# A decoder layer on one core: scan, attention and routing in groups of four sequences; a handful of steps put elsewhere in the hand-written order of four engines

## The chip, the cores and the metric

One core of one Trainium2 chip runs the whole kernel. The metric is the device time of one launch in microseconds (us). Before the change, three runs took 1070.59, 1071.73 and 1072.76 us; the median is 1071.73 us.

## The reference

The input is 32 sequences of 128 tokens with 128 channels, all float32. Three sublayers follow each other, each with a residual and a layer norm behind it. `_ssm_scan` is a linear recurrence over time, `h[t] = a[t]*h[t-1] + b[t]`.

```python
# 1 state space layer, 256 inner channels, 16 states
xs, res = split(x @ W_in)
u = silu(causal_conv4(xs) + conv_b)
x_dbl = u @ W_x                                   # dt_rank, B, C
delta = softplus(x_dbl[..., :dt_rank] @ W_dt + b_dt)
hs = _ssm_scan(exp(delta[..., None] * A), delta[..., None] * Bm[:, :, None, :] * u[..., None])
y = (einsum('bldn,bln->bld', hs, Cm) + u * D) * silu(res)
x = _layernorm(x + y @ W_out)
# 2 attention, 16 heads of 8, rotary, causal; keys and values from ctx
q = apply_rope(x @ Wq.T); k = apply_rope(ctx @ Wk.T); v = ctx @ Wv.T
x = _layernorm(x + softmax(mask(q k^T / sqrt(8))) v @ Wo.T + bo)
# 3 eight experts, two for each token by its largest logits
logits = x @ gate_w.T; routing_weights, selected = phi_routing(logits)
x = _layernorm(x + sum_e wte[:, e] * ((silu(x @ w1[e].T) * (x @ w3[e].T)) @ w2[e].T))
```

## The kernel before

The 32 sequences are worked on in G = 8 groups of S = 4; the loop counter is `m` (or `g`). One group has a scan part and an attention part. When all groups are done, a loop over 72 tiles computes the experts, and a last part adds and normalizes. The change touches only the eight groups, which fill the first 770 us.

Scan part: 256 channels times 16 states are cut into NU = 16 units, `k` = 0 to 15. For each unit TensorE spreads the inputs (`entries`, line 1366, matmuls of line 1386), ScalarE makes the decays (`decay`, line 649, four activations of line 654), VectorE runs the scan (`states`, line 914, instruction of line 924), and GpSimd multiplies the result by C (`times_c`, line 494, instruction of line 498); for unit 15 VectorE does that itself (`last_times_c`, line 926). Four finished units are then summed by TensorE into `y_ps` (`y_add`, line 1398, 32 matmuls of line 1408). I call these sums folds 0 to 3; fold 2 wants units 8 to 11, fold 3 wants unit 15 too.

Around units 12 to 15 the first half of the layer's output is normalized into `x1`, and what the attention needs is made from it: `x1_t` (transposes, line 1459), `x1_in` (ScalarE copies them to `x1T`, line 681), `queries` (matmuls of line 1468), `rope_q` (VectorE, line 969), `add_q` (line 975 on VectorE for the first half, line 501 on GpSimd for the second), `scores(g, 0, 0)` (line 1470). The scores also want `k_heads`, four masked copies of the keys by ScalarE (`own_k`, line 671), which may start behind fold 2. Then come fold 3, `gated` (VectorE), `scores(g, 0, 1)`, `maxima` (VectorE) and `exps` (ScalarE, line 685; one call is the exponentials of eight of a sequence's 16 heads), and this goes on for the four sequences until the attention part ends.

Group m's loop also carries work of its neighbours: `w` = m-1 (second norm, logits, ranks), `e` = m+1 (step sizes, `du_t` and `duT_out`, keys), `c` = m+2 (convolution, `res`, `res_out`, `silus`). `du_t(e, r, 6)` (line 1351, two halves r) transposes into bank 6, and `duT_out(e, r, 6)` (line 644) is ScalarE's copy out of it. Both halves use bank 6, so `du_t(e, 1, 6)` waits until `duT_out(e, 0, 6)` is done (`at(pe, "duT_sb", 2 * m + 1)`, lines 1359 and 1360).

At the end of a group, for each of four sequences t, `inverses_t` and `heads_v` (TensorE) give the attention output, `normed` (VectorE) scales it into `aoT`, and `second_out` (line 1524) multiplies by Wo and adds the residual. `second_stats`, `second_spread` and `second_norm` (VectorE) normalize the sum inside the next group's units 2 and 3. `scatter` (GpSimd, line 525) sends the rows of group m-2 to their experts, one transfer ahead of each `times_c` of units 0 to 7; it waits for `spots_out` (VectorE, line 1071).

The order is written out by hand: each engine has its own program, runs it strictly in order, and waits on semaphores with `at(engine, name, count)`. Two waits have their own meaning here: `rotq_sb` counts `rope_q`, `q_sb` counts `add_q`. PSUM has eight banks: `pair_a` (banks 0, 1), `pair_b` (2, 3), `y_ps` (4, 5), and banks 6 and 7.

## Time and profile before

| | |
|---|---|
| median of the runs shown | 1071.73 us |
| the profiled execution: its time, its span | 1072.76 us, 1071.0 us |
| TensorE matmuls | 944.1 us busy, 88% |
| VectorE | 683.6 us, 64% |
| ScalarE | 716.7 us, 67% |
| GpSimd | 567.9 us, 53% |
| mean granted clock of TensorE | 0.962 |

The page names the engines PE (TensorE), DVE (VectorE), ACT (ScalarE), POOL (GpSimd), and PEld for the loads of weights. The busy share of TensorE is high because of the expert loop behind 796 us. In the groups the engines hand work to each other, so the chain of waits and the timeline, not the shares, tell what a group lasts. A group takes some 90 us, and the trace repeats itself from one to the next; most rows below are of group 3, whose opening (from fold 2 to the first exponentials of the second half) lies between 360 and 377 us.

### The profile page before, as it was taken

What the parts mean: (1) busy time and instruction counts of PE and PEld (TensorE: products, weight loads), DVE (VectorE), ACT (ScalarE), POOL (GpSimd) and SP (SyncE); (2) the same over time, 40 slices, a digit from 0 to 9 for tenths busy, and PEclk for the clock granted to TensorE, in tenths of its full rate; (3) what the DMA queues carried; (4) which work ended last, traced back from release to release, by engine and by line L of the source; (5) the groups of instructions that cost most, each with busy time, mean ns of one, the idle gap of its engine ahead of it and who ended that gap; (6) DMA issues with size and microseconds to landing.
All of it is one profiled execution on the core that took longest, in us unless ns stands there. A gap on an engine that the chain in (4) does not pass through costs nothing.

```text
span 1071.0 us, 28079 instructions
## 1 busy us (share of the span) xinstructions
PE 944.1 (88%) x9703; PEld 537.3 (50%) x9704; DVE 683.6 (64%) x1379; ACT 716.7 (67%) x2212; POOL 567.9 (53%) x387
## 2 busy tenths in 40 slices
PE   6699999989899899998989879878739999999997
PEld 2344554454454455445545435543416666666662
DVE  1377787786777678677777867867535444444437
ACT  2577886986897788588779847756604444444446
POOL 2487368459729937954972984592232323223310
PEclk9899999999999999999999979988959999999999
DMA  4515105200700610340060051004221111111135
GB/s 120 123 38 139 31 2 110 62 12 28 143 14 21 138 31 18 78 98 10 16 149 12 20 116 27 12 12 158 97 63 35 40 44 40 44 40 44 40 110 156
DMA packets 69227, 66.69 MB, mean 62 GB/s; under 512 B 9728, under 2 KB 63104, under 8 KB 68736
## 3 DMA queue, kind: packets, MB, share of 16 engines
q1 hardware_dynamic: 63856, 55.59, 21.1%
q0 software_dynamic: 4352, 8.99, 2.3%
q8 instruction: 69, 1.13, 0.5%
q10 hardware_dynamic: 912, 0.67, 0.3%
q14 instruction: 38, 0.31, 0.1%
HBM read 49.09 MB, written 16.13 MB: 61 GB/s over the span
## 4 chain that ended last, share of the span: by engine, by line
PE 48%; issue 19%; POOL 13%; ACT 10%; DVE 9%; DMA 2%; SPq 0%; POOLq 0%; DVEq 0%; ACTq 0%
PE pair_a L1687 6%; PE pair_b L1688 6%; PE bank L1701 6%; ACT prob L695 6%; POOL xg L530 4%; POOL prob L498 4%; PE y_ps L1408 3%; PE y_ps L1693 3%; PE pair_b L1488 3%; PE bank L1305 2%; PE y_ps L1488 2%; PE bank L1499 2%; POOL hst L498 2%; DVE hst L924 2%; DVE prob L924 2%
## 5 line engine op out<-in xcount | busy, mean ns | idle before, releaser
L654 ACT ACTIVATE decays<-w,a_neg 128x256 f32<-128x256 f32 x512 | 220.5, 510 | 31.0 <-DVE hst L924 17.5
L569 POOL DMA_INDIRECT y<-aoT,dest x72 | 69.4, 963 | 173.9 <-DVE aoT L1235 169.6
L498 POOL TENSOR_TENSOR hst<-hst,c_rep 128x1024 f32<-128x1024 f32 x64 | 151.2, 2367 | 15.3 <-DVE hst L924 14.4
L498 POOL TENSOR_TENSOR prob<-prob,c_rep 128x1024 f32<-128x1024 f32 x56 | 132.2, 2365 | 7.3 <-DVE prob L924 6.5
L530 POOL DMA_INDIRECT xg<-x_all,pos x64 | 64.6, 1009 | 91.7 <-DVE pos L1074 80.5
L1194 DVE TENSOR_TENSOR zpos<-zabs,pair_b 128x512 f32<-128x512 f32 x74 | 51.0, 689 | 81.4 <-PE pair_b L1688 81.4
L924 DVE TENSOR_TENSOR_SCAN prob<-decays,pair_b 128x1024 f32<-128x1024 f32 x32 | 73.1, 2284 | 44.8 <-issue 29.3
L695 ACT ACTIVATE prob<-pair_b,nmax 128x128 f32<-128x128 f32 x256 | 90.2, 400 | 4.8 <-DVE nmax L982 4.8
L695 ACT ACTIVATE prob<-y_ps,nmax 128x128 f32<-128x128 f32 x256 | 90.6, 413 | 0.0
L1408 PE MATMUL y_ps<-hst,sum 128*32 128x256 f32 x512 | 69.8, 420 | 19.3 <-POOL prob L498 19.3
L490 POOL TENSOR_TENSOR w<-diag,b_tok 128x1024 f32<-128x1024 f32 x32 | 60.6, 1924 | 48.1 <-ACT b_tok L636 26.0
L1386 PE MATMUL pair_b<-w,du_tok 64*32 64x256 f32 x2048 | 72.6, 393 | 7.2 <-DVE prob L924 6.8
L1687 PE MATMUL pair_a<-w,qk 128*128 x148 | 77.7, 608 | 0.5 <-ACT qk L833 0.5
L924 DVE TENSOR_TENSOR_SCAN prob<-decays,pair_a 128x1024 f32<-128x1024 f32 x32 | 72.9, 2280 | 7.5 <-PE pair_a L1386 4.1
L924 DVE TENSOR_TENSOR_SCAN hst<-decays,pair_b 128x1024 f32<-128x1024 f32 x32 | 72.6, 2270 | 6.8 <-PE pair_b L1386 3.9
L850 ACT ACTIVATE decays<-y_ps 128x512 f32<-128x512 f32 x72 | 43.0, 597 | 50.4 <-PE y_ps L1693 50.4
L1688 PE MATMUL pair_b<-w,qk 128*128 x148 | 76.7, 600 | 0.0
L1701 PE MATMUL bank<-prob,decays 128*128 x576 | 76.1, 275 | 0.0
L1499 PE MATMUL bank<-ident,prob 128*128 128x128 f32 x512 | 70.7, 279 | 5.2 <-ACT pT L705 5.2
L837 ACT ACTIVATE zabs<-pair_a 128x512 f32<-128x512 f32 x74 | 44.2, 597 | 45.3 <-PE pair_a L1687 45.3
L1386 PE MATMUL pair_a<-w,du_tok 64*32 64x256 f32 x1792 | 62.9, 390 | 9.4 <-DVE hst L924 4.5
L1499 PEld LDWEIGHTS bank<-ident,prob 128*128 128x128 f32 x512 | 55.1, 141 | 31.3 <-issue 18.4
(287 smaller groups left out, 2157.7 us busy)
## 6 DMA issues: line engine op xcount, KB each, us to landing
w<-d_dram SPq DMA_DIRECT2D x64, 256.0 KB, 6.6
c_rep<-c_dram SPq DMA_DIRECT2D x64, 128.0 KB, 4.0
qk<-xg SPq DMA_DIRECT2D x79, 65.0 KB, 1.9
d_dram<-zpos SPq DMA_DIRECT2D x8, 512.0 KB, 3.2
xn<-in_x SPq DMA_DIRECT2D x8, 256.0 KB, 3.0
cn<-in_ctx SPq DMA_DIRECT2D x8, 256.0 KB, 3.2
mask_b<-in_mask SPq DMA_DIRECT2D x8, 256.0 KB, 3.1
w<-in_w1T SPq DMA_DIRECT2D x1, 2048.0 KB, 7.7
```

The source lines that it names most:

```text
L498: g_.tensor_tensor(by_state(ring(k)), by_state(ring(k)), c_rep[:, :, toks[r]].rearrange("p q (i t) -> p i q t", i=2), ALU.mult).then_inc(s ...
L530: pool.indirect_dma_start(xg[:, :], bass.IndirectOffsetOnAxis(ap=pos[:, t, k:k + 1], axis=0), x2_all[:, w * S + t, :], None).then_inc(s["s ...
L569: pool.indirect_dma_start(y2[:, :], bass.IndirectOffsetOnAxis(ap=dest[:, b:b + 1], axis=0), ys[:, b % 4, :], None).then_inc(s[f"y_out{b % ...
L654: last = A(by_state(decays[:, k % 2, :])[:, :, q, :], delta_rep[:, b, toks[r]].rearrange("p (i t) -> p i t", i=2), ACT.Exp, scale=a_neg[:, ...
L695: last = A(prob[:, t % 2, c, j, :], bank[2 + c][:, j * L:(j + 1) * L], ACT.Exp, bias=nmax[:, t % 2, h:h + 1], accum_out=den[:, t % 2, h:h ...
L924: v_.tensor_tensor_scan(ring(k), decays[:, k % 2, :], pair(k)[:, :, :].rearrange("p i c -> p (i c)"), 0.0, ALU.mult, ALU.add).then_inc(s[" ...
L1386: last = MM(pair(k)[32 * j:32 * j + 32, i, :].rearrange("p (q y t) -> p q y t", q=NQ, y=2)[:, :, y, :], du_tok[half, r, y, 32 * b:32 * b + ...
L1408: last = MM(y_ps[32 * i:32 * i + 32, r, h * HT:(h + 1) * HT].rearrange("p (i t) -> p i t", i=2), sum32[:, :], by_state(ring(4 * x + i))[:, ...
L1499: last = TR(bank[6 + c % 2][:, j * L:(j + 1) * L], prob[:, t % 2, c, j, :], ident[:, :])
L1687: MM(bank[b], xsT[:, b, :], w1[:, bass.ds(e, 1), :].rearrange("p a f -> p (a f)"), start=True, stop=True).then_inc(s["up_ps"], 1)
L1688: MM(bank[2 + b], xsT[:, b, :], w3[:, bass.ds(e, 1), :].rearrange("p a f -> p (a f)"), start=True, stop=True).then_inc(s["up_ps"], 1)
L1701: last = MM(bank[6][:, b * P:(b + 1) * P], gT[:, b, c, :], w2[:, bass.ds(e, 1), c, :].rearrange("p a d -> p (a d)"), start=(c == 0), stop= ...
```

## The change

Seven edits, all in the order or the place of steps:

1. `add_q(m, 0)` goes from VectorE (behind `rope_q(g, 0)`, ahead of `last_times_c`) to GpSimd, behind the last `times_c` and ahead of the wait for `hc_last`.
2. ScalarE: `res_out(c, 1)`, `x1_in(g, 0)`, `own_k(g, 0)` and `own_k(g, 1)` stand, in this order, in the loop at k == 14; `duT_out(e, 0, 6)` follows, then `own_k` 2 and 3, `duT_out(e, 1, 6)`, and only then `silus(c)`.
3. TensorE: `du_t(e, 1, 6)` goes from behind `scores(g, 0, 0)` into the loop at k == 15, ahead of `queries(g, 0)`.
4. TensorE: `entries(m, 2)` goes from ahead of `heads_v(g, S - 1)` to the loop of the next group, behind both `second_out`; its wait is now for `aoT_sb` of all four sequences.
5. `heads_v` of the last sequence writes bank 1 in place of bank 6; its wait for `route` comes along.
6. `second_out` of the first three sequences writes bank 6 in place of bank 7.
7. VectorE: `second_stats` is in two calls, sequences 0 to 2 ahead of `states(m, 2)`, sequence 3 behind it.

```diff
@@ POOL
+                add_q(m, 0)
                 if e is not None:
                     at(pool, "hc_last", m + 1)
@@ ACT
-                        if k == 13:
-                            res_out(c, 0)
+                        if k in (13, 14):
+                            res_out(c, k - 13)
...
-                own_k(g, 0)
-                own_k(g, 1)
-                if c is not None:
-                    res_out(c, 1)
+                    if k == 14:
+                        x1_in(g, 0)
+                        own_k(g, 0)
+                        own_k(g, 1)
+                if e is not None:
+                    duT_out(e, 0, 6)
                 own_k(g, 2)
-                x1_in(g, 0)
                 own_k(g, 3)
                 if e is not None:
-                    duT_out(e, 0, 6)
+                    duT_out(e, 1, 6)
                 if c is not None:
                     silus(c)
-                if e is not None:
-                    duT_out(e, 1, 6)
@@ DVE
+                    second_stats(w, range(S - 1))
                 for k in range(2, NU):
                     states(m, k)
                     if w is not None:
                         if k == 2:
-                            second_stats(w)
+                            second_stats(w, range(S - 1, S))
...
                 rope_q(g, 0)
-                add_q(g, 0)
                 last_times_c(g)
@@ PE
-                    at(pe, "aoT_sb", S * m - 1)
+                    at(pe, "aoT_sb", S * m)
                     at(pe, "rdenT_sb", m)
-                    at(pe, "route", 8 * (m - 2) + 6)
...
+                if t == S - 1 and g:
+                    at(pe, "route", 8 * (g - 1) + 6)
...
-                        last = MM(bank[values_bank(t)][32 * c:32 * c + 32, 0:L], v_block[:, t, 4 * c + j, :], pT_half[c // 2][:, c % 2, j, :],
+                        last = MM(bank[t % 2][32 * c:32 * c + 32, 0:L], v_block[:, t, 4 * c + j, :], pT_half[c // 2][:, c % 2, j, :],
...
-                b = bank[7]
+                b = bank[7 if S - 1 in ts else 6]
...
-                    if k + 1 < NU and (k > 1 or not m):
+                    if k + 1 < NU:
                         entries(m, k + 1)
...
-                        if k == 14:
-                            du_t(e, 0, 6)
+                        if k in (14, 15):
+                            du_t(e, k - 14, 6)
...
                 scores(g, 0, 0)
-                if e is not None:
-                    du_t(e, 1, 6)
                 y_add(g, 3)
...
                 inverses_t(g, S - 1)
-                if e is not None:
-                    entries(e, 2)
                 heads_v(g, S - 1)
```

The first place is TensorE at the opening of the attention part (group 0; the rows of the other groups read the same). `bank6<-ident,zabs` is `du_t`, `bank7<-ident,x1` is `x1_t`, the two with `aoT` are `queries`, the next two are `scores(g, 0, 0)`, `y_ps` is fold 3. Before:

```order
L1386 MATMUL pair_b<-w1,du_tok 32x4x64 x16
L1363 MATMUL bank6<-ident,zabs 128x128 x4
L1462 MATMUL bank7<-ident,x1 128x128 x2
L1468 MATMUL bank7<-aoT,wqT 128x256
L1468 MATMUL bank7<-aoT,wqrT 128x256
L1481 MATMUL pair_b<-mbias,identb 128x512 x2
L1488 MATMUL pair_b<-hst,qk 128x512 x2
L1363 MATMUL bank6<-ident,zabs 128x128 x4
L1408 MATMUL y_ps<-hst,sum32 32x256 x2
```

Changed:

```order
L1378 MATMUL pair_b<-w1,du_tok 32x4x64 x16
L1356 MATMUL bank6<-ident,zabs 128x128 x4
L1454 MATMUL bank7<-ident,x1 128x128 x2
L1356 MATMUL bank6<-ident,zabs 128x128 x4
L1460 MATMUL bank7<-aoT,wqT 128x256
L1460 MATMUL bank7<-aoT,wqrT 128x256
L1473 MATMUL pair_b<-mbias,identb 128x512 x2
L1480 MATMUL pair_b<-hst,qk 128x512 x2
L1400 MATMUL y_ps<-hst,sum32 32x256 x2
```

The second `du_t` has moved up past the scores and past the queries.

The second place is ScalarE at the same opening, from the decays of unit 15 to the table load of `silus`. `sres<-bank6` is `res_out(c, 1)`, `hst<-qk,own` is `own_k`, `aoT<-bank7` is `x1_in(g, 0)`, `du_tok<-bank6` is `duT_out`. Before:

```order
L654 ACTIVATE decays<-w3,a_neg 128x2x128 x4
L674 ACTIVATE hst<-qk,own 128x512 x2
L600 ACTIVATE sres<-bank6 128x512
L674 ACTIVATE hst<-qk,own 128x512
L683 ACTIVATE aoT<-bank7 128x256
L674 ACTIVATE hst<-qk,own 128x512
L647 ACTIVATE du_tok<-bank6 128x512
L603 ACT_TABLE_LOAD
```

Changed:

```order
L651 ACTIVATE decays<-w3,a_neg 128x2x128 x4
L597 ACTIVATE sres<-bank6 128x512
L680 ACTIVATE aoT<-bank7 128x256
L671 ACTIVATE hst<-qk,own 128x512 x2
L644 ACTIVATE du_tok<-bank6 128x512
L671 ACTIVATE hst<-qk,own 128x512 x2
L644 ACTIVATE du_tok<-bank6 128x512
L600 ACT_TABLE_LOAD
```

`x1_in` now stands ahead of all four `own_k`, and two of them stand between it and the first `duT_out`.

The third place is TensorE at the end of a group. `pair_a<-ident,rden_wide` is `inverses_t(g, 3)`, `pair_a<-w1,du_tok` is `entries` of unit 2 of the next group, `v_block` is `heads_v` (eight rows, two shown), `x1b` and `woT` are `second_out`, `w_dtl` is `low_steps`. Before:

```order
L1508 MATMUL pair_a<-ident,rden_wide 128x128
L1386 MATMUL pair_a<-w1,du_tok 32x4x64 x16
L1520 MATMUL bank6<-pT,v_block 32x128 x2
L1520 MATMUL bank6<-hst,v_block 32x128 x2
...
L1529 MATMUL bank7<-x1b,ident 128x384
L1531 MATMUL bank7<-woT,aoT 128x128 x3
L1529 MATMUL bank7<-x1b,ident 128x128
L1531 MATMUL bank7<-woT,aoT 128x128
L1322 MATMUL y_ps<-u,w_dtl 128x512 x2
```

Changed:

```order
L1500 MATMUL pair_a<-ident,rden_wide 128x128
L1514 MATMUL pair_a<-pT,v_block 32x128 x2
L1514 MATMUL pair_a<-hst,v_block 32x128 x2
...
L1523 MATMUL bank6<-x1b,ident 128x384
L1525 MATMUL bank6<-woT,aoT 128x128 x3
L1523 MATMUL bank7<-x1b,ident 128x128
L1525 MATMUL bank7<-woT,aoT 128x128
L1378 MATMUL pair_a<-w1,du_tok 32x4x64 x16
L1315 MATMUL y_ps<-u,w_dtl 128x512 x2
```

The entries of unit 2 have moved behind the last product of `second_out`, and the banks are others.

## Rows read from the trace of the kernel before

**Rows 1.** Waits, whole run: who waited for whom, us in total, times, longest.
```profile
POOL xg L530 <- DVE pos L1074: 80.5, 8, 19.8
```
**Rows 2.** Chain that ended last, group 3: start, length, what.
```profile
369.77 1.91 PE y_ps L1408 x32
...
376.67 1.87 ACT prob L695 x11
```
**Rows 3.** Timeline of ScalarE, opening of group 3: start, length, what, idle before.
```profile
362.34 1.34 ACT L674 ACTIVATE hst<-qk,own 128x512 f32<-128x512 f32 x2 [1.52 <-PE y_ps L1408]
...
365.18 0.38 ACT L683 ACTIVATE aoT<-bank 128x256 f32<-128x256 f32 x1 [0.41 <-PE bank L1462]
365.46 0.71 ACT L674 ACTIVATE hst<-qk,own 128x512 f32<-128x512 f32 x1
...
371.57 0.60 ACT L647 ACTIVATE du_tok<-bank 128x512 f32<-128x512 f32 x1
...
376.23 0.30 ACT L661 ACTIVATE lnv<-mv,eps_col 128x2 f32<-128x2 f32 x1 [1.27 <-DVE mv L957]
```
**Rows 4.** Timeline of TensorE, the same stretch.
```profile
364.76 0.38 PE L1462 MATMUL bank<-ident,x 128*128 128x128 f32 x2
365.62 0.70 PE L1468 MATMUL bank<-aoT,wqT 128*128 128x256 f32 x2 [0.47 <-ACT aoT L683]
...
368.06 1.13 PE L1488 MATMUL pair_b<-hst,qk 32*128 32x512 f32 x4 [0.57 <-DVE qk L977]
369.12 0.66 PE L1363 MATMUL bank<-ident,zabs 128*128 128x128 f32 x4
```
**Rows 5.** Timeline of VectorE, the same stretch.
```profile
366.79 0.76 DVE L972 TENSOR_TENSOR rotq<-bank,rope 128x256 f32<-128x256 f32 x2
367.58 0.42 DVE L977 TENSOR_TENSOR qk<-rotq 128x256 f32<-128x256 f32 x1
367.92 1.22 DVE L929 TENSOR_TENSOR prob<-prob,c_rep 128x1024 f32<-128x1024 f32 x1
```
**Rows 6.** Lines 907, 490 and 503: ns min/median/max, starts; then POOL's first L490.
```profile
L907 DVE TENSOR_TENSOR zabs<-zpos,u x2: 691/1538/2386, 33.6 to 34.2; 128x512 f32<-128x512 f32 x2
...
L490 POOL TENSOR_TENSOR w<-diag,b_tok x32: 1895/1902/2343, 33.8 to 648.8; 128x1024 f32<-128x1024 f32 x32
...
L503 POOL TENSOR_TENSOR qk<-rotq x8: 722/738/742, 114.7 to 744.3; 128x256 f32<-128x256 f32 x8
...
33.79 2.22 POOL L490 TENSOR_TENSOR w<-diag,b_tok 128x1024 f32<-128x1024 f32 x1 [26.03 <-ACT b_tok L636]
```
**Rows 7.** Stretches of group 4: engines' busy us, then granted clock, DMA.
```profile
448.00:452.00 4.00, 1.90 (x24) 1.07 (x28) 3.46 (x4) 2.71 (x7) 4.00 (x2) 0.83 0.70 182
452.00:456.00 4.00, 4.00 (x49) 1.53 (x42) 0.09 (x1) 2.54 (x4) 4.00 (x3) 0.74 1.03 209
```
**Rows 8.** Chain that ended last, group 7.
```profile
728.42 2.08 PE pair_b L1488 x4
730.49 3.62 PE y_ps L1408 x32
```
**Rows 9.** Timeline, end of group 0 and opening of group 1.
```profile
138.63 1.10 PE L1386 MATMUL pair_a<-w,du_tok 64*32 64x256 f32 x32 [0.41 <-issue]
138.72 0.67 DVE L997 COPY hst<-bank 128x512 f32<-128x512 f32 x1
...
147.97 2.38 POOL L498 TENSOR_TENSOR prob<-prob,c_rep 128x1024 f32<-128x1024 f32 x1 [1.50 <-DVE prob L924]
...
184.49 0.63 PE L1363 MATMUL bank<-ident,zabs 128*128 128x128 f32 x4 [0.64 <-ACT sres L600]
```
**Rows 10.** Timeline, start of group 4, and the end of group 7.
```profile
409.87 2.28 DVE L924 TENSOR_TENSOR_SCAN prob<-decays,pair_a 128x1024 f32<-128x1024 f32 x1
...
415.64 2.38 POOL L498 TENSOR_TENSOR prob<-prob,c_rep 128x1024 f32<-128x1024 f32 x1
...
768.38 0.89 DVE L1012 BATCH_NORM_STATS2 stats<-bank 128x6 f32<-128x128 f32 x4 [1.58 <-PE bank L1531]
```

More of the change, by code:

```diff
@@ L267, in pair @@
             return y_ps if k == 0 else (pair_a, pair_b)[k % 2]
-        def values_bank(t):
-            return 6 if t == S - 1 else t % 2
         def ring(k):
@@ L973, in rope_q @@
                        rope[:, i, :].unsqueeze(1).broadcast_to((P, 2, L)), ALU.mult).then_inc(s["rotq_sb"], 1)
-            def add_q(g, r):
-                at(dve, "rotq_sb", 4 * g + 2 * r + 2)
-                TT(qk[:, 0, toks[r]], rotq[:, 0, toks[r]], rotq[:, 1, toks[r]], ALU.add).then_inc(s["q_sb"], 1)
             def maxima(g, t, k):
@@ L1006, in normed, with second_stats @@
                 at(dve, "pv_ps", S * g + t + 1)
-                TT(aoT[:, t * L:(t + 1) * L], bank[values_bank(t)][:, 0:L], rdenT[:, t % 2], ALU.mult).then_inc(s["aoT_sb"], 1)
-            def second_stats(w):
-                at(dve, "wo_ps", 2 * w + 2)
-                for t in range(S):
-                    end = v_.bn_stats(stats2[:, t, :], bank[7][:, t * D:(t + 1) * D])
+                TT(aoT[:, t * L:(t + 1) * L], bank[t % 2][:, 0:L], rdenT[:, t % 2], ALU.mult).then_inc(s["aoT_sb"], 1)
+            def second_stats(w, ts):
+                at(dve, "wo_ps", 2 * w + (2 if S - 1 in ts else 1))
+                for t in ts:
+                    end = v_.bn_stats(stats2[:, t, :], bank[7 if t == S - 1 else 6][:, t * D:(t + 1) * D])
                 end.then_inc(s["ln2_stat"], 1)
             def second_spread(w):
-                at(dve, "ln2_stat", w + 1)
+                at(dve, "ln2_stat", 2 * w + 2)
                 for t in range(S):
@@ L1023, in second_norm @@
                 for t in range(S):
-                    v_.tensor_scalar(x2_all[:, w * S + t, 0:D], bank[7][:, t * D:(t + 1) * D], mv2[:, t, 0:1],
+                    v_.tensor_scalar(x2_all[:, w * S + t, 0:D], bank[7 if t == S - 1 else 6][:, t * D:(t + 1) * D], mv2[:, t, 0:1],
                                      rstd2[:, t:t + 1], ALU.subtract, ALU.mult).then_inc(s["x2_sb"], 1)
@@ L1152, in _ @@
             w = G - 1
-            second_stats(w)
+            second_stats(w, range(S - 1))
+            second_stats(w, range(S - 1, S))
             second_spread(w)
```

## The prediction

> **What bounds the kernel now.** I read the chain of waits first, then the timeline of one group, engine by engine, because no engine is busy all through a group. The experts' loop and the last part are untouched, so only the first 770 us count.
>
> A group has three stretches with different limits. From its start to fold 2 GpSimd sets the pace in groups 2 to 7: it waits once for `pos` (the eight waits of [rows 1], one a group's worth of scatters) and then runs scatters and products without a gap, while TensorE, VectorE and ScalarE have time to spare: unit 2 is scanned from 409.87 on and multiplied only at 415.64 [rows 10]. In groups 0 and 1 there is no scatter, and GpSimd waits for the scans, 1.50 us at one unit [rows 9].
>
> From fold 2 to the first exponentials of the second half (the opening) one thing follows the other: `x1_t` at 364.76, `x1_in` 365.18, `queries` 365.62, `rope_q` 366.79, `add_q` 367.58, scores 368.06, second `du_t` 369.12, fold 3 369.77, and exponentials from 376.67 [rows 2 to 5]. Nothing in that list but the `du_t` has room. Behind it ScalarE's exponentials carry the attention part, so whatever the opening loses, the group loses.
>
> **The opening, part by part.** I work through group 3 and then say where the other groups differ.
>
> *ScalarE's order and the second transpose.* In the kernel before, three `own_k` run from 362.34 on while ScalarE has to wait for `x1T` anyway [rows 3]. Changed, `x1_in` stands ahead of them and still starts at 365.18, since `x1_t` is issued where it was. The next instruction can start at 365.46; two `own_k` take 1.34 together [rows 3], which brings the first `duT_out` to 366.7, and with 0.60 for it to 367.3. TensorE meanwhile holds the second `du_t`, which wants that copy, and behind it in its queue stand `queries`, the scores and fold 3. It issues `du_t` at 367.35 and `queries` about 0.5 later, at 367.85 in place of 365.62 [rows 4]: 2.2 us late. `rope_q` began 1.17 behind `queries`, so it moves from 366.79 to 369.0. VectorE has nothing to put there, as `last_times_c` stands behind `rope_q`.
>
> *`add_q` on GpSimd.* From `rope_q`'s start to the scores 1.27 us pass now, 0.42 of them `add_q` on VectorE [rows 4, 5]. GpSimd takes 0.74 for the same sum [rows 6] and a few hundredths for one more handover, which alone makes 1.6. But `last_times_c` (1.22 us, both operands in SBUF) now starts at the very moment `add_q` does. The trace has one place where a VectorE product of two SBUF operands meets a GpSimd product: of the two `L907`, the first took 0.69; the second started at 34.2, inside GpSimd's first `L490` (33.79, 2.22 long), and took 2.39, ending half a microsecond behind that one's end. And the `L490` that had started under the first `L907` took 2.22 where the median is 1.90 [rows 6]. So each waited for the other, whoever came second. VectorE is first here (its next instruction starts as `rope_q` ends), so `add_q` waits for all but the first hundredths of 1.22; with part of its fixed cost beside the wait I take 1.0. Then `rope_q` to scores is 2.6, 1.35 more than now.
>
> The Trainium skill, SBUF — State Buffer, section "Who interferes with whom", says the same as a rule and for either order: a VectorE instruction with two SBUF inputs contends with a GpSimd instruction that reads SBUF, and the second to issue blocks until the first is through. By the rule the add costs 1.35; without it 0.35. The trace agrees at its only place. The rule speaks against this edit, which looks free if one counts only that VectorE loses 0.42.
>
> *What is gained.* The second `du_t` no longer lies between scores and fold 3: 369.12 to 369.77, 0.65 [rows 2, 4]. Fold 3 then starts 2.2 + 1.35 - 0.65 = 2.9 late. It does not have to wait for `last_times_c`, which ends at 371.0 while the scores end at 372.7. ScalarE stays hidden: from 365.2 on it has `x1_in`, four `own_k`, two `duT_out` and `silus`; three `own_k` more behind `x1_in` than now make 1.9, and it waited 1.27 for the second norm's statistics [rows 3], which come 2.9 later.
>
> Sum over groups, without the clock:
> - groups 2 to 6: 5 x 2.9 = 14.5.
> - groups 0 and 1: here `du_t` waited 0.64 for `res_out(c, 1)` [rows 9], which stood behind two `own_k` and is now ahead of them. So 2 x (2.9 - 0.65) = 4.5.
> - group 7 has no `du_t` and no `silus`: only the add, 1.35.
> Together 20.35.
>
> **The end of a group.** Entries of unit 2 took TensorE's time between `inverses_t` and `heads_v` (138.63, 1.10 long [rows 9]); `heads_v` could not have started there, since it also wants VectorE's last `pT` copy (138.72 to 139.39 [rows 9]). Now TensorE idles there and does the entries behind `second_out`. Unit 2's scan starts some 1.9 later, with 0.66 of statistics inside the gap; units 3 on are about 0.95 late. In group 1, where GpSimd waits for scans, this counts: +0.95. In groups 2 to 7 unit 2 had 5.8 us from the start of its scan to its product, of which the scan is 2.3 [rows 10]: 3.5 of cover, nothing lost; if that cover were gone it would be 0.95 each, 5.7. In group 7's end the four statistics of 0.89 [rows 10] shrink to one behind the last product: -0.55. The waits for `aoT` and `route` were met by then. Bounds for this part: -2 to +7; I take +0.4.
>
> **The clock.** TensorE's clock falls to half (1.2 GHz) in some openings. In group 4 TensorE worked 1.90 of 4 us and then had 0.83 and 0.74 of its clock [rows 7]; 4 x 0.17 + 4 x 0.26 = 1.7 us lost. In group 7 the scores took 2.08 and fold 3 3.62 [rows 8] against 1.13 and 1.91 [rows 2, 4]: 2.65 lost. Changed, every opening has two new gaps, from 365.1 to 367.35 and from 369.4 to 371.7; between `x1_t` and the scores TensorE works 2.2 of 6.9 us, less than in the stretch of group 4. I expect the fall in six of groups 0 to 6, at the mean of the two prices, 2.15, which is 12.9. Groups 4 to 6 pay about 1.6 each today, 4.8, so 8.1 more. Bounds: -4.8 if all of today's go and no new one comes, to 7 x 2.65 - 4.8 = 13.8.
>
> **The sum.** 20.35 + 0.4 + 8.1 = 28.9. Of the profiled execution, 1072.76 becomes 1101.6; it lay 1.03 above the median of the runs, so 1100.6 there. I say 1100.5.
>
> **Rivals.**
> 1. *The queue and the lock, no new fall of the clock.* +20.8, with today's falls where they are: 1092.5. For it: group 3's opening keeps the full clock today (fold 3 in 1.91 [rows 2]) although TensorE waits in it too [rows 4]. Against: the new gaps are over 2 us, twice in one opening.
> 2. *No lock between the two vector engines.* Eight times 1.0 less: 12.8 without the clock, 1084.5; with it 1092.6. For it: only one meeting is in the trace, at another pair of lines. Against: both its instructions were lengthened.
> 3. *The opening isn't late, and the kernel is faster.* The place is TensorE's wait at the second `du_t`. Were the first `duT_out` done by 365.1, `queries` would go where it does now, and the gains would stand alone: 0.65 in seven groups, 0.65 more in groups 0 and 1, 0.55 at the end and today's falls of groups 4 to 6, together 4.55 + 1.3 + 0.55 + 4.8 = 11.2, so 1060.5. It decides at that point: `duT_out` must end before `x1_t` does. Against it: its queue puts `x1_in` and two `own_k` ahead of it, and `x1_in` itself waits for `x1_t`.
> 4. *All is hidden.* The delay of the opening is made up by slack behind it. For it: GpSimd waits long for `pos`. Against: `pos` comes at the end of ScalarE's exponentials, not before. 1072.
>
> **How the numbers follow.** My forecast (queue, lock, clock) has 0.52 with its own range 1094 to 1110; rival 1 0.2; rival 2 0.18 (its two values alike); rival 3 0.05; rival 4 0.05. From 1084 to 1110 lies all but the 0.1 of rivals 3 and 4 and a little of rival 2 and of the top. A difference of 0.2%, 2.1 us, is about what measurement tells from none. Faster is rival 3, 0.05; same is most of rival 4, 0.04; slower the rest, 0.91.
>
> **What would show it.** In the profile after: TensorE's second `du_t` released by ScalarE's `du_tok` copy, with `queries` 2.2 later behind `x1_t` than now; ScalarE idle between `res_out` and `x1_in`; `add_q` on GpSimd at 1.7 to 1.8 us in the first halves and 0.74 in the second (0.74 in both would mean no lock); fold 3 at 3.6 us in most groups, with a granted clock under 0.8 around it; unit 2's scan nearly 2 later behind unit 1's; from `pos` to fold 2 the same length in groups 2 to 7. If `queries` starts as early as now, the main term is wrong.

## The result, and the profile after

The changed kernel takes 1101.59 us (median of 4 runs, 1100.39 to 1105.46), against 1071.81 of the kernel before, run beside it. The ratio is 1.027, with a 95% interval of 1.024 to 1.030: slower by 29.8 us. The forecast was 1100.5. The eleven executions of the changed kernel on record lie between 1094.46 and 1105.46 us, with a median of 1100.87 and mean granted clocks of 0.951 to 0.963, so the clock of TensorE does not cost the same in each; what follows is read from one of them. The profiled execution took 1100.28 us, its span is 1098.4, and its mean granted clock 0.955 (before: 1072.76, 1071.0 and 0.962).

From the page of the changed kernel come the row of busy times and, from its waits, the row that answers to [rows 1], with one that is new (who waited for whom, us in total, times, longest):

```profile
PE 951.8 (87%) x9703; PEld 539.7 (49%) x9704; DVE 680.6 (62%) x1371; ACT 717.0 (65%) x2212; POOL 581.6 (53%) x395
...
POOL qk L499 <- DVE rotq L968: 88.4, 15, 15.9
...
POOL xg L526 <- DVE pos L1066: 80.5, 8, 19.8
```

GpSimd still waits 80.5 us for `pos`; that the stretch behind it has kept its length is shown by the last rows of the table below. The new wait for `rotq` is only how long GpSimd stands ready for `add_q`; most of it cost nothing.

The opening of group 3, whose `x1_t` lies 12.4 us later in this trace, first on TensorE (start, length, line, operation, idle time before and what ended it). It answers to [rows 4]:

```profile
372.74 0.41 PE L1400 MATMUL y_ps<-hst,sum 128*32 128x256 f32 x2 [0.53 <-POOL prob L494]
...
377.18 0.38 PE L1454 MATMUL bank<-ident,x 128*128 128x128 f32 x2
...
379.83 0.63 PE L1356 MATMUL bank<-ident,zabs 128*128 128x128 f32 x4 [2.27 <-ACT du_tok L644]
380.29 0.60 PE L1460 MATMUL bank<-aoT,wqT 128*128 128x256 f32 x2
...
383.88 1.13 PE L1480 MATMUL pair_b<-hst,qk 32*128 32x512 f32 x4 [2.13 <-POOL qk L499]
```

The second `du_t` (379.83) waits 2.27 us for ScalarE's `du_tok` copy, and `queries` (380.29) stands behind it: 3.11 behind `x1_t`, where it was 0.86. The scores wait 2.13 for GpSimd's sum. Those are the two new gaps. On ScalarE (answers to [rows 3]):

```profile
377.59 0.38 ACT L680 ACTIVATE aoT<-bank 128x256 f32<-128x256 f32 x1 [1.23 <-PE bank L1454]
377.87 1.32 ACT L671 ACTIVATE hst<-qk,own 128x512 f32<-128x512 f32 x2
379.10 0.58 ACT L644 ACTIVATE du_tok<-bank 128x512 f32<-128x512 f32 x1
```

ScalarE now idles 1.23 us ahead of `x1_in`, in which it used to do `own_k`, and then does two `own_k` (1.32) while TensorE waits for the copy behind them. On VectorE and GpSimd (VectorE's rows answer to [rows 5]):

```profile
381.36 0.76 DVE L968 TENSOR_TENSOR rotq<-bank,rope 128x256 f32<-128x256 f32 x2 [2.15 <-PE bank L1460]
382.03 1.22 DVE L925 TENSOR_TENSOR prob<-prob,c_rep 128x1024 f32<-128x1024 f32 x1
382.19 1.63 POOL L499 TENSOR_TENSOR qk<-rotq 128x256 f32<-128x256 f32 x1 [2.54 <-DVE rotq L968]
```

The sum takes 1.63 and ends 0.57 behind `last_times_c`. What the clock did, from the stretches of the same opening and of the next group's (us, busy time of each engine, granted clock, DMA), which answer to [rows 7]:

```profile
376.00:380.00 4.00, 1.73 (x40) 1.05 (x25) 2.29 (x1) 2.77 (x6) 3.65 (x2) 1.00 1.14 204
380.00:384.00 4.00, 1.87 (x12) 1.18 (x12) 1.89 (x3) 3.97 (x7) 1.81 (x2) 1.00 1.05 189
384.00:388.00 4.00, 4.00 (x37) 1.62 (x38) 1.42 (x3) 3.97 (x13) 4.00 (x3) 0.72 0.63 153
476.00:480.00 4.00, 2.27 (x6) 0.50 (x4) 1.62 (x3) 3.97 (x5) 3.44 (x2) 0.50 0.57 117
480.00:484.00 4.00, 4.00 (x35) 1.54 (x33) 1.30 (x3) 2.97 (x17) 4.00 (x4) 0.50 0.41 88
```

In group 3 the clock falls just behind the scores, in group 4 it is at 1.2 GHz through both of its stretches. The chain that ended last shows the price (answers to [rows 2, 8]):

```profile
383.88 1.13 PE pair_b L1480 x4
385.01 2.82 PE y_ps L1400 x32
...
478.27 2.08 PE pair_b L1480 x4
480.35 3.57 PE y_ps L1400 x32
```

Fold 3 took 1.91 in group 3 before, and 2.82 now; in group 4 it is 3.57, and the scores 2.08 instead of 1.13.

All groups together, with each interval taken start to start from the timelines (`pos` is the start of VectorE's copy that releases GpSimd):

| interval | before | after | difference |
|---|---|---|---|
| `x1_t` to `queries`, groups 0 to 6 | 0.86 | 3.12 | +2.26 |
| `rope_q` to scores, all eight | 1.27 | 2.53 | +1.26 |
| scores to fold 3, at full clock | 1.64 | 1.06 | -0.58 |
| fold 2 to `x1_t`, groups 0 and 1 | 5.12 | 4.43 | -0.68 |
| fold 2 to `x1_t`, groups 4, 5, 6 | 6.08, 6.01, 5.99 | 4.44, 4.44, 5.00 | -1.64, -1.57, -0.99 |
| `scores(g, 0, 1)` of group 0 to fold 2 of group 1 | 73.91 | 75.12 | +1.21 |
| `pos` to next fold 2, groups 2 to 6 | 43.11 to 43.30 | 43.15 to 43.29 | none |
| `pos` to next fold 2, group 7 | 39.27 | 38.28 | -0.99 |

By groups, from one `scores(g, 0, 1)` to the next (the first from the start), the growth is 4.2 (0.7 of it ahead of the first fold 2), 4.6 (with the 1.2 at its front), 3.7, 4.0, 4.4, 4.8, 1.9 and -0.5: 27.1 of the 27.4 us by which the span grew.

### The profile page after: what moved, and what is told of

The parts are those of the page before. It is cut to its first block, busy times and chain, and to the rows that moved or that the text cites. A ratio compares the mean times of both kernels' runs of the same rounds, so it can differ in the third digit from the quotient of the medians.

```text
span 1098.4 us, 28085 instructions
## 1 busy us (share of the span) xinstructions
PE 951.8 (87%) x9703; PEld 539.7 (49%) x9704; DVE 680.6 (62%) x1371; ACT 717.0 (65%) x2212; POOL 581.6 (53%) x395
## 3 DMA queue, kind: packets, MB, share of 16 engines
q8 instruction: 69, 1.13, 0.4%
## 4 chain that ended last, share of the span: by engine, by line
PE 45%; POOL 20%; issue 19%; ACT 7%; DVE 5%; DMA 1%; SPq 0%; POOLq 0%; DVEq 0%; ACTq 0%
POOL prob L494 7%; PE pair_a L1677 6%; PE pair_b L1678 6%; PE bank L1691 6%; ACT prob L692 5%; POOL hst L494 5%; POOL xg L526 4%; PE y_ps L1400 3%; PE y_ps L1683 3%; PE pair_b L1480 3%; PE bank L1298 2%; PE y_ps L1480 2%; PE bank L1491 2%; PE pair_a L1514 2%; POOL qk L499 1%
## 5 line engine op out<-in xcount | busy, mean ns | idle before, releaser
L526 POOL DMA_INDIRECT xg<-x_all,pos x64 | 65.4, 1022 | 91.7 <-DVE pos L1066 80.5
L1400 PE MATMUL y_ps<-hst,sum 128*32 128x256 f32 x512 | 72.5, 433 | 10.3 <-POOL prob L494 10.3
L1400 PE MATMUL y_ps<-prob,sum 128*32 128x256 f32 x512 | 72.6, 433 | 0.0
```

Of the source, the lines that this page charges most:

```text
L526: pool.indirect_dma_start(xg[:, :], bass.IndirectOffsetOnAxis(ap=pos[:, t, k:k + 1], axis=0), x2_all[:, w * S + t, :], None).then_inc(s["s ...
L1400: last = MM(y_ps[32 * i:32 * i + 32, r, h * HT:(h + 1) * HT].rearrange("p (i t) -> p i t", i=2), sum32[:, :], by_state(ring(4 * x + i))[:, ...
```

## The experiments

Ratios are to the kernel before, with their 95% intervals. That kernel took 1070.9, 1071.8 and 1071.2 us beside the three sets of experiments. `a_` names start from the changed kernel, `b_` names from the kernel before, `c_` names combine edits.

### Where the add stands: a_addq, b_addq, a_turn

**a_addq**: the changed kernel with the sum of the first half back on VectorE.

```diff
-                add_q(m, 0)                # GpSimd
...
                 rope_q(g, 0)
+                add_q(g, 0)                # VectorE
                 last_times_c(g)
```

> The changed kernel with one edit undone: add_q(m, 0) is again on VectorE between rope_q and last_times_c. Theory (the two engines block each other): from rope_q to the scores 1.27 us again in place of 2.53, in all eight groups, so 10.1 us less than the changed kernel's 1101.6: 1091.5; down to 1087 where the shorter gap on TensorE also spares falls of the clock. Rival (no blocking, only the slower engine and one more handover, 0.36 us a group): 1098.7.

Measured: 1081.9 (1081.4 to 1083.4), ratio 1.011 [1.009, 1.013]: 19.7 under the changed kernel, twice what was expected. By the intervals the add alone is 1.26 less the 0.16 by which fold 3 now waits for `last_times_c`, so 1.1 in eight groups, 8.8. The rest is the clock, but not all of it in the openings. The two profiled executions differ by 18.8: the openings give 8.7 for the add and 6.1 for the clock, and 4.4 lie ahead of the first fold 2 (2.6) and behind the last opening (1.8), where the two kernels do the same work. With the second gap gone, TensorE's wait ahead of the scores is short again, and fold 3 runs at full clock in group 3. Here are its rows of that opening:

```profile
370.17 0.38 PE L1458 MATMUL bank<-ident,x 128*128 128x128 f32 x2
372.83 1.08 PE L1360 MATMUL bank<-ident,zabs 128*128 128x128 f32 x4 [2.27 <-ACT du_tok L643]
...
376.93 1.13 PE L1484 MATMUL pair_b<-hst,qk 32*128 32x512 f32 x4 [0.68 <-DVE qk L972]
```

The first gap is there as before (2.27), the second is 0.68. The clock did fall in the first (the transposes took 1.08 for 0.63), but was back by the scores (1.13). Group 5 reads the same, and in group 1 the scores (2.08) and fold 3 (3.20) are slow too; in the other openings of groups 0 to 6 the clock was up from `queries` on. So the first gap alone brought a fall in three of seven.

**b_addq**: the opposite, the kernel before with only the add moved to GpSimd.

```diff
+                add_q(m, 0)                # GpSimd, ahead of hc_last's wait
...
                 rope_q(g, 0)
-                add_q(g, 0)                # VectorE
                 last_times_c(g)
```

> The kernel before with that one edit alone: add_q(m, 0) on GpSimd. Theory: add_q takes 1.70 us while last_times_c runs, rope_q to scores 2.53, eight times 1.26 more: 1081.9, up to 1086 with new falls of the clock. Rival (only 0.36 a group): 1074.7. If add_q's delay is hidden by fold 3's own wait for last_times_c: 1072.

Measured: 1093.5 (1087.9 to 1096.8), ratio 1.020 [1.016, 1.023]. This one edit costs 22.5, against 10 to 14 expected. `rope_q` to scores is 2.53 in every group, as in the changed kernel. In groups 2, 3, 4 and 6 scores to fold 3 went to between 2.86 and 3.05, and fold 3 took 3.71 to the next VectorE product instead of 2.00. The row of group 3:

```profile
376.78 2.03 PE L1484 MATMUL pair_b<-hst,qk 32*128 32x512 f32 x4 [1.78 <-POOL qk L503]
```

A gap of 1.78 and scores at half clock: one added wait here can be enough for a fall. It was not in groups 0, 1 and 5, whose scores took 1.13 behind gaps of 2.13, 2.14 and 1.85.

**a_turn**: the changed kernel in which `last_times_c` also waits for the first half's sum, so the two never overlap.

```diff
             def last_times_c(m):
                 at(dve, "h_sb", NU * m + NU)
+                at(dve, "q_sb", 2 * m + 1)
```

> The changed kernel, but last_times_c on VectorE waits until add_q(m, 0) on GpSimd is done, so the two no longer run side by side. Theory (blocking): add_q falls from 1.70 to 0.74 us, the scores come 0.93 earlier, and fold 3, which then waits for last_times_c, starts 2.9 behind rope_q in place of 3.6: 0.7 less in eight groups, 1096. Rival (GpSimd's add is slow in this place for another reason, its operands or its first use): add_q stays at 1.7, last_times_c ends later by as much, and the time rises to about 1103.

Measured: 1084.6 (1083.2 to 1088.1), ratio 1.014 [1.011, 1.016]. Line 499 (ns minimum, median, maximum) in the changed kernel, then in this one:

```profile
L499 POOL TENSOR_TENSOR qk<-rotq x16: 727/1190/1698, 102.7 to 771.4; 128x256 f32<-128x256 f32 x16
```

```profile
L499 POOL TENSOR_TENSOR qk<-rotq x16: 713/729/742, 100.4 to 758.2; 128x256 f32<-128x256 f32 x16
...
375.81 0.72 POOL L499 TENSOR_TENSOR qk<-rotq 128x256 f32<-128x256 f32 x1 [2.54 <-DVE rotq L969]
...
376.63 1.23 DVE L926 TENSOR_TENSOR prob<-prob,c_rep 128x1024 f32<-128x1024 f32 x1 [0.89 <-issue]
...
376.59 1.13 PE L1481 MATMUL pair_b<-hst,qk 32*128 32x512 f32 x4 [1.22 <-POOL qk L499]
```

All sixteen sums take 0.71 to 0.74; in the changed kernel, the eight of the first halves took 1.63 to 1.70. So the lock between the two vector engines is shown, and not only read from one meeting: taking away the overlap, and nothing else, gives back 0.9 us in each. Rival 2 is out. By the intervals this saves 0.92 ahead of the scores and costs 0.35 ahead of fold 3 (which now waits for `last_times_c`), 4.6 in eight groups; 5.6 were expected and 17.0 gained. With a wait of 1.22 in place of 2.13 ahead of the scores the clock stayed up through the openings of groups 1 to 4, and fell in those of 0, 5 and 6. Of the 15.4 between the two profiled executions, 4.6 are the turn, 5.8 the clock in the openings, and 4.5 lie ahead of the first fold 2 and behind the last opening.

### The order of the opening: b_order, a_dut_silu

**b_order**: the kernel before with ScalarE's new order and `du_t(1)` ahead of `queries`, and nothing else (calls written on one line, without their conditions).

```diff
-                own_k(g, 0); own_k(g, 1); res_out(c, 1); own_k(g, 2)
-                x1_in(g, 0); own_k(g, 3); duT_out(e, 0, 6); silus(c); duT_out(e, 1, 6)
+                res_out(c, 1); x1_in(g, 0); own_k(g, 0); own_k(g, 1)
+                duT_out(e, 0, 6); own_k(g, 2); own_k(g, 3); duT_out(e, 1, 6); silus(c)
...
-                scores(g, 0, 0); du_t(e, 1, 6); y_add(g, 3)
+                du_t(e, 1, 6)              # ahead of queries
+                scores(g, 0, 0); y_add(g, 3)
```

> The kernel before with the new order on ScalarE (res_out, x1_in and two own_k at k = 14, silus last) and the second du_t ahead of queries on TensorE, nothing else. Theory: queries 2.26 later behind x1_t, du_t gone from between scores and fold 3 (-0.58): 7 x 1.68 = 11.8, less 2 x 0.68 for the earlier res_out in groups 0 and 1, so +10.4: 1082.2, and up to 8 more for falls of the clock, 1086 as the likeliest. Rival (the order costs nothing and the loss comes from add_q and the clock): 1072 to 1075.

Measured: 1081.6 (1080.1 to 1082.2), ratio 1.010 [1.008, 1.012], so 10.7 slower. `x1_t` to `queries` is 3.12. The 2.2 late `queries` are this edit's doing, by themselves.

**a_dut_silu**: the changed kernel with `du_t(1)` back behind the scores, and `silus` ahead of the second copy.

```diff
-                du_t(e, 1, 6)              # ahead of queries
...
                 scores(g, 0, 0)
+                du_t(e, 1, 6)
                 y_add(g, 3)
...
-                duT_out(e, 1, 6); silus(c)
+                silus(c); duT_out(e, 1, 6)
```

> The changed kernel with the second du_t again behind scores(g, 0, 0) and silus again ahead of the second duT_out; add_q stays on GpSimd. Theory: queries starts 0.86 behind x1_t again in place of 3.12, but du_t lies before fold 3 again (+0.58), so 1.68 less in seven groups: 11.8 less, 1089.8, the falls of the clock as they are; ScalarE's own_k behind x1_in end at 368, before the scores want them. Rival (x1_in ahead of own_k is itself what delays, through own_k and exps): under 3 us less, 1099 or more.

Measured: 1089.5 (1085.2 to 1091.8), ratio 1.016 [1.013, 1.020]; 12.1 gained, 0.86 again from `x1_t` to `queries`. Clock falls remain in groups 0 and 2 to 6, since the gap ahead of the scores does. Together b_order and this run show the first term from both sides.

Without the clock, the intervals of b_order give 5 x (2.26 - 0.58) + 2 x (2.26 - 0.58 - 0.68), 10.4, against 10.7 measured. That the two are so near is in part luck. Its clock fell newly in group 3 (`x1_t` 5.94 behind fold 2, scores 2.08, fold 3 3.62; 3.9 us), stayed down ahead of `x1_t` in group 4 (6.02), and was up or sooner back in groups 5 and 6 (4.43 and 4.86; 2.6 us less). b_addq gives 8 x 1.26 = 10.1 by its interval and 22.5 measured, so 12.4 of it is the clock. Both gaps can bring a fall. The first alone did in one opening here and in three of a_addq; the second alone did in four of b_addq and in six of a_dut_silu.

### The clock by itself: a_warm

**a_warm**: the changed kernel with seven products of 128 columns, whose result is used by nobody, in each of the two new gaps.

```diff
+                            if k == 15:
+                                at(pe, "h_sb", NU * g + NU - 1)
+                                keep_warm(7, 0)
                             du_t(e, k - 14, 6)
...
+                if k == 0 and t == 0:
+                    keep_warm(7, 0)
                 if k == 0 and t in (0, 2):
                     at(pe, "q_sb", ...)
```

> The changed kernel with 7 unused 128-column products on TensorE in each of its two new gaps: ahead of the second du_t and between the two parts of scores(g, 0, 0). They write a bank that nobody reads then. Theory (what is above the clock-free sum is TensorE's clock): no fall behind the gaps, 1101.6 less the 11 us of falls, and 0.2 to 0.5 a group lost where a filler ends late: 1091 to 1094. Rival (the clock costs little, the engines' orders cost the rest): 1101 or more, since fillers only add work.

Measured: 1085.9 (1084.4 to 1087.7), ratio 1.014 [1.011, 1.016]: 15.7 under the changed kernel, from work added. The same opening of group 3 in it:

```profile
371.24 0.38 PE L1454 MATMUL bank<-ident,x 128*128 128x128 f32 x2
371.46 1.73 PE L1449 MATMUL pair_a<-ident 128*128 128x128 f32 x14
373.89 0.63 PE L1356 MATMUL bank<-ident,zabs 128*128 128x128 f32 x4 [0.71 <-ACT du_tok L644]
...
377.96 1.13 PE L1482 MATMUL pair_b<-hst,qk 32*128 32x512 f32 x4 [0.59 <-POOL qk L499]
```

`du_t` is 2.65 behind `x1_t` here as in the changed kernel: in groups 0 to 6 the fillers delay nothing. In groups 0 to 6 `queries` to `rope_q` is 1.07, scores to fold 3 is 1.06 and fold 3 takes 2.00 to the product behind it, all at full clock. In group 7, which has the second filler alone, it ran at half clock and cost 1.3. Of the 15.9 us between the two profiled executions, 11.1 come from the eight groups; 2.4 lie ahead of the first filler and 2.4 behind the last opening, where both kernels do the same work. So some 11 of the 29.8 us hang on the falls in the openings; the medians of four runs cannot say it more closely.

### The end of the group: b_end

**b_end**: the kernel before with only the edits of the end of a group: `heads_v` of the last tile in bank 1, `route` awaited there, entries of unit 2 behind `second_out`, and the statistics in two parts.

```diff
-        bank[values_bank(t)]
+        bank[t % 2]
...
-                    at(pe, "aoT_sb", S * m - 1)
+                    at(pe, "aoT_sb", S * m)
...
-                            second_stats(w)
+                            second_stats(w, range(S - 1, S))
```

> The kernel before with the end-of-group edits alone: entries of unit 2 behind second_out, heads_v of the last sequence in bank 1, second_out in banks 6 and 7, second_stats in two calls. Theory: +1.2 in group 1, nothing in groups 2 to 7, -0.5 at the end: 1072.5. Rival (no cover in groups 2 to 7): 0.95 more in six groups, 1077.5 to 1078. Rival (the gap is filled, the split pays): 1070.

Measured: 1067.6 (1065.9 to 1068.8, 10 runs), ratio 0.996 [0.995, 0.997]: these edits alone make the kernel before faster by 4.2. The theory had the wrong sign. Only the second rival had the right one, for another reason and with less than half of the size. Fold 2 of group 4 in the kernel before (TensorE's timeline), then in b_end with the stretch that answers to [rows 7]:

```profile
450.10 0.41 PE L1408 MATMUL y_ps<-hst,sum 128*32 128x256 f32 x2 [2.12 <-POOL prob L498]
...
452.13 0.65 PE L1408 MATMUL y_ps<-hst,sum 128*32 128x256 f32 x2
```

```profile
451.01 0.41 PE L1405 MATMUL y_ps<-hst,sum 128*32 128x256 f32 x2 [0.91 <-POOL prob L494]
...
452.12 0.39 PE L1405 MATMUL y_ps<-hst,sum 128*32 128x256 f32 x2
...
448.00:452.00 4.00, 3.09 (x59) 1.39 (x58) 3.96 (x8) 3.33 (x10) 4.00 (x3) 1.00 0.75 201
```

VectorE's units are about a microsecond later, so TensorE's entries and `dt` products are too, and its wait for GpSimd ahead of fold 2 shrinks from 2.12 to 0.91. Behind the wait the clock fell in the one and not in the other: the products shown take 0.65 and 0.39. Fold 2 to `x1_t` in groups 4 to 6 went from 6.08, 6.01 and 5.99 to 4.49, 4.48 and 4.75. That is 4.4, and group 7's scores and fold 3 came at full clock too, 2.5; the +1.2 of group 1 is in it as forecast, and another 0.9 was lost between `scores(g, 0, 1)` of group 6 and fold 2 of group 7. These make 4.8, against 4.9 in the span and 4.2 in the medians.

One pair of traces would not show this, since the fall comes and goes: the kernel before waits 2.20 and 2.19 in groups 2 and 3 too, and its `x1_t` comes there at 4.48. But all the runs together do. In groups 2 to 5 of the four kernels without the end-of-group edits (before, b_addq, b_order, b_dut) the wait is 2.09 to 2.22, and `x1_t` comes 5.94 or more behind fold 2 in 8 of 16 openings. In the seven with them (changed, a_addq, a_turn, a_dut_silu, a_warm, b_end, c_end) the wait is 0.53 to 1.42, and it is 4.43 to 4.49 in all 28. Group 6 is another case: its wait grew (2.21 before, 3.43 in b_end, 3.46 in the changed kernel) and the clock still falls there, for a shorter time.

With this the three parts, each made alone on the kernel before, add up: 22.5 (b_addq) + 10.7 (b_order) - 4.2 (b_end) = 29.0, and the whole change cost 29.8. The clock falls in other groups in each of them, so the closeness of this sum is no proof.

### What the readings are worth: b_dut, b_fill, c_end, c_fill

**b_dut**: the second `du_t` behind fold 3, which keeps what is good in moving it, an earlier fold 3, without the wait ahead of `queries`.

```diff
                 scores(g, 0, 0)
-                du_t(e, 1, 6)
                 y_add(g, 3)
+                du_t(e, 1, 6)
```

> The kernel before with the second du_t behind fold 3 (in place of between scores(g, 0, 0) and fold 3). Theory: fold 3 starts 0.42 to 0.58 earlier in seven groups (last_times_c ends 0.2 after the scores would), the copy duT_out comes about 0.2 later on ScalarE, which has 1.27 to spare: 3 to 4 us less, 1067.5 to 1069. Rival (ScalarE's exponentials of the first half now end last): no gain, 1072.

Measured: 1067.7 (1063.8 to 1070.3, 12 runs), ratio 0.996 [0.995, 0.998]. Scores to fold 3 went to 1.22, and not 1.06, since `last_times_c` then ends last; that is the lower end of what was expected.

**b_fill**: the kernel before with five unused products ahead of fold 2 in groups 2 to 5.

```diff
+                    if k == 13 and c is not None and m > 1:
+                        at(pe, "res_sb", 2 * m + 1)
+                        keep_warm(5, 6)
                     if k in (9, 13):
                         y_add(m, k // 4 - 1)
```

> The kernel before with five unused 128-column products on TensorE ahead of fold 2 in groups 2 to 5, where TensorE waits 2.2 us for GpSimd today. They start when res_out(c, 0) is done. Theory (the end-of-group edits alone gained 4 us because they made that wait shorter and the clock stayed up): x1_t 4.5 behind fold 2 in groups 4 and 5 too in place of 6.0, 3.1 us less, some more where group 6 profits: 1067.5 to 1069. Rival (their gain is of another kind, the statistics or the banks): 1072.

Measured: 1068.9 (1066.7 to 1071.5), ratio 0.998 [0.996, 0.999]. It does with added work a part of what b_end does with order: in groups 2 to 5 `x1_t` comes 4.48 or 4.49 behind fold 2.

```profile
449.75 1.38 PE L1457 MATMUL bank<-ident 128*128 128x128 f32 x10 [1.19 <-ACT sres L600]
451.06 0.41 PE L1408 MATMUL y_ps<-hst,sum 128*32 128x256 f32 x2
```

**c_end**: b_end, with `du_t(1)` behind fold 3, and, in groups 0 and 1, `res_out(c, 1)` ahead of `own_k` and `x1_in` ahead of the third of them. **c_fill**: b_fill with the same additions.

```diff
+                if c is not None and m < 2:
+                    res_out(c, 1)
                 own_k(g, 0)
                 own_k(g, 1)
-                if c is not None:
+                if c is not None and m > 1:
                     res_out(c, 1)
-                own_k(g, 2)
+                if m > 1:
+                    own_k(g, 2)
                 x1_in(g, 0)
+                if m < 2:
+                    own_k(g, 2)
```

> The kernel before with what paid or should pay: the end-of-group edits, the second du_t behind fold 3, and, in groups 0 and 1, res_out(c, 1) ahead of own_k. add_q stays on VectorE, the rest of ScalarE's order stays. Theory (the parts add up): -4.2 for the end, -3 for du_t (0.42 in seven groups), -1.3 for res_out: 1063. Rival (the gains of the end and of du_t are the same falls of the clock): 1066.

> The kernel before with the five unused products ahead of fold 2, the second du_t behind fold 3 and res_out(c, 1) ahead of own_k in groups 0 and 1; the end of the group as before. Theory: -3.5 for the clock, -3 for du_t, -1.3 for res_out, and without the 1.2 that the end-of-group edits cost group 1: 1063 to 1064, about the same as the version with those edits. Rival: fillers end late and cost 0.2 to 0.5 in four groups, 1066.

Measured: c_end 1064.3 (1060.8 to 1066.1), ratio 0.993 [0.992, 0.995]; c_fill 1063.3 (1061.5 to 1067.3), ratio 0.993 [0.992, 0.995]. The two cannot be told apart, and both came out about as expected. They are 6.9 and 7.9 us faster than the kernel before. Of the change, the end of the group is worth keeping, and by the intervals an earlier `res_out` in groups 0 and 1 (fold 2 to `x1_t` 4.44 for 5.12; no run has it alone); the add on GpSimd and `du_t` ahead of `queries` are not.

## Why the prediction came out, point by point

- **`queries` late.** Forecast 2.2 a group in groups 0 to 6, measured 2.26, with the releaser named (TensorE's wait for `du_tok`). b_order and a_dut_silu show the cause by adding and removing it. Rival 3, the faster kernel, needed `duT_out` to end ahead of `x1_t` and is out: in group 3 it ends at 379.7, `x1_t` at 377.6.
- **The add.** Forecast 1.35, measured 1.26; the sum itself 1.63 to 1.70, forecast 1.7 to 1.8. The Trainium skill, SBUF — State Buffer, section "Who interferes with whom", has the second to issue of such a pair blocked until the first is through. a_turn agrees: 0.72 beside nothing, 1.63 beside a product of 1.22. Fully blocked it would take 1.22 and then 0.72, 1.94 less the 0.16 by which it began later: 1.78. It took 1.63 to 1.70, so 0.08 to 0.15 less; that a part of its fixed cost lay in the wait is the forecast's reading, and no run shows it apart.
- **The gain at fold 3.** Forecast -0.65, measured -0.58; `res_out` -0.65 and -0.68.
- **The sum without the clock.** 20.35 + 0.4 forecast. The intervals at full clock give 5 x 2.94 + 2 x 2.26 + 1.3 + 1.2 = 21.7. The mechanism and the size held.
- **The wait at `pos`.** Forecast: same length from `pos` to fold 2. Measured: same to 0.1 in groups 2 to 6, and 0.99 shorter in group 7. Rival 4 is out: nothing behind the opening made up for it.
- **New falls of the clock: right sum, wrong sites.** Forecast six of seven openings at 2.15, 12.9. The intervals give 1.3, 1.2, 0.8, 1.2, 3.1, 3.4 and 0 for groups 0 to 6, 11.0. So six groups pay and rival 1 is out, but four of them pay about half of the price, and two half as much again. "Fold 3 at 3.6 in most groups" missed: fold 3 to the next VectorE product was 3.7 in groups 4 and 5, 2.9 to 3.3 in groups 0, 1 and 3, and 2.00 in groups 2 and 6. The forecast had priced the two gaps as one, but each can bring a fall by itself. In groups 0, 1 and 3 it came behind the scores, so behind the second. In groups 2, 4 and 5 it came behind the first: `queries` to `rope_q` took 1.92, 1.59 and 1.88 there, and 1.07 in groups 0, 3 and 6. The fillers of a_warm give the same size, 11.1 of the profiled executions' 15.9.
- **Today's falls: the right number, the wrong reason.** Forecast -4.8, measured -4.2 (1.64 + 1.57 + 0.99). I had them vanish into the new ones, in one account for the opening. b_end shows that they go by themselves in groups 4 and 5, since the end-of-group edits shorten the wait ahead of fold 2; b_fill removes them there with nothing but unused products. In group 6 the fall is still there, only shorter, and why is open. This is the step that failed. I had costed those edits at +0.4 by their place on the path, and left out what they do to the length of a wait that costs nothing by itself. Alone they are worth -4.2.
- **Unit 2's scan.** Forecast 1.9 later behind unit 1's; in the changed kernel's trace it is 3.0 (5.39 instead of 2.39):

```profile
423.59 2.29 DVE L920 TENSOR_TENSOR_SCAN hst<-decays,pair_b 128x1024 f32<-128x1024 f32 x1
...
425.97 0.68 DVE L1004 BATCH_NORM_STATS2 stats<-bank 128x6 f32<-128x128 f32 x3
428.98 2.29 DVE L920 TENSOR_TENSOR_SCAN prob<-decays,pair_a 128x1024 f32<-128x1024 f32 x1 [2.33 <-issue]
...
426.82 1.09 PE L1378 MATMUL pair_a<-w,du_tok 64*32 64x256 f32 x32
```

  Its entries end at 427.91, and the scan starts 1.07 behind them. What holds it there the trace does not say ("issue"). It is so in groups 2 to 7 of this one trace. In the six other runs with these edits, a_turn and a_warm with the very same code here among them, the scan starts 0.15 to 0.17 behind the entries and 2.1 later than before, so the forecast's 1.9 was close and the rest is not the edits' doing. The cover of 3.5 took all of it, as `pos` to fold 2 shows.
- **The end.** Forecast -0.55. In the changed kernel's trace the last statistics end 3.59 behind `pos`, where it was 3.65:

```profile
794.58 0.29 DVE L999 TENSOR_TENSOR aoT<-pair_a,rdenT 128x128 f32<-128x128 f32 x1 [1.66 <-PE pair_a L1514]
795.29 1.05 DVE L1004 BATCH_NORM_STATS2 stats<-bank 128x6 f32<-128x128 f32 x4 [0.42 <-PE bank L1525]
```

  VectorE's last `aoT` waits 1.66 where it waited 0.72. Again a reader of `pair_a` starts 1.07 behind the end of its products (793.51), and again in this trace alone: in the six other runs with these edits that wait is 0.72, and the statistics end 3.20 or 3.21 behind `pos`. There the term is -0.45, near the forecast.
- **Group 7.** Forecast +1.35, measured -0.5, and the step that missed is "only the add". `rope_q` to scores grew by 1.33. But this group has no `du_t` that waits for a copy, so ScalarE's new order brings it only the earlier `x1_in`: before, `x1_in` stood behind three `own_k`, and `queries` waited 2.39 for it. Here are its `x1_t` and `queries`, before and changed:

```profile
723.15 0.44 PE L1462 MATMUL bank<-ident,x 128*128 128x128 f32 x2
725.98 0.70 PE L1468 MATMUL bank<-aoT,wqT 128*128 128x256 f32 x2 [2.39 <-ACT aoT L683]
...
749.77 0.44 PE L1454 MATMUL bank<-ident,x 128*128 128x128 f32 x2
750.68 0.70 PE L1460 MATMUL bank<-aoT,wqT 128*128 128x256 f32 x2 [0.47 <-ACT aoT L680]
```

  `queries` now starts 0.91 behind `x1_t` in place of 2.83, and `rope_q`, which then stands behind VectorE's last scan, 3.15 in place of 4.00: 0.85 gained. Another 0.96 was gained ahead of the group's fold 2; I have no cause for that part. The scores (2.08 and 2.07) and fold 3 (3.71 to the next VectorE product in both) ran at half clock before and after.

So the forecast's 28.9 is made of terms that held (queue, lock, fold 3: 20.35 against 20.5), a clock account that held as a sum (8.1 against about 6.8), and small terms, some of which missed (group 1's end +1.2 for +0.95, the last statistics -0.06 for -0.55, group 7 -0.5 for +1.35; and 0.7 ahead of the first fold 2 and 0.3 behind the groups, which no term foresaw). The nearness of 1100.5 to 1101.6 is in part luck: the profiled execution grew by 27.5, and the median by 29.8.

## What to carry to other kernels

A sum moved from VectorE to an idle GpSimd is not free if VectorE starts a product of two SBUF operands at the same moment; look what the old engine does in that instant, and give the two a turn each. When a copy out of a bank stands between an in-order queue and its next product, count what the copying engine has queued ahead of it. And treat the length of TensorE's waits as a cost of its own: an edit off the critical path that lengthens or shortens one can move the time by more than its place there says, through the clock.

## What the runs showed of the hardware

- The granted clock of TensorE fell behind gaps of about 2 us, but not behind each. Behind the wait of 2.12 ahead of fold 2 it was 0.83 and then 0.74 [rows 7], with 0.91 in the same place 1.00. Over all runs, waits of 2.09 to 2.22 there brought a fall in 8 of 16 openings, and waits of 0.53 to 1.42 in none of 28. In the changed kernel it was 0.72 behind the two gaps of group 3 (2.27 and 2.13), and in group 4 it was 0.50 behind the first (2.27) already, while the same two gaps as in group 3 left fold 3 of group 6 at 2.00.
- Unused products in a gap can pay for themselves: fourteen in each of groups 0 to 6 and seven in group 7 made the changed kernel 15.7 us faster, 11.1 us of it in the groups by the profiled executions.
- VectorE and GpSimd: a GpSimd sum of 128x256 went from 0.72 to 1.63-1.70 beside a VectorE product of 1.22, in all eight groups.
- Open: the 1.07 us between the end of products in `pair_a` and their first reader on VectorE, in groups 2 to 7 and at the end of group 7 of the changed kernel's trace. The same code in a_turn and a_warm shows 0.15 to 0.17.
